# Folding a norm's chunks on VectorE before one sum on TensorE, and a new order of the setup

## The edit

Three things. In the attention, VectorE adds the chunks of each norm, and their squares, in bf16 down to one tile each; TensorE multiplies each by the matrix of 1/1024 once, two steps after the last addition. ScalarE no longer copies x1 to bf16 for ln2; VectorE adds the pairs from the f32 tile instead. The later steps move by one, and the eight tiles of squares lie in `sq`, `meanb`, `rstd` and `var`. In the experts, the pair sums of n1 and n2 are added up on VectorE too, and TensorE sums once per half, behind the first chunk of the following projection. In the setup, the steps of both halves form one sequence, distributed anew: the four steps with the keys and values run in one block between two products, `synL` is loaded in two parts, the weights of the modulation are spread, `mwv` is asked for later and `mwo` after the `eqT` weights instead of before, and x waits for the last part of `kT`.

The diff, cut to its core:

```diff
-            def stat(key, i, n, mean_rhs, sq_rhs, bm, bq):
-
-                if i == 0:
-                    claim(bm, key + ("mean",))
-                    claim(bq, key + ("meansq",))
-                if mean_rhs is not None:
-                    t.matmul(P[bm][:], sums[:], mean_rhs[0], start=i == 0, stop=mean_rhs[1])
-                t.matmul(P[bq][:], sums[:], sq_rhs, start=i == 0, stop=i == n - 1).then_inc(
-                    S["mm"], C.sig("mm", key + ("stat", i)))
+            def stat(key, bm, bq, mean, square):
+
+                claim(bm, key + ("mean",))
+                claim(bq, key + ("meansq",))
+                t.matmul(P[bm][:], sums[:], mean, start=True, stop=True)
+                t.matmul(P[bq][:], sums[:], square, start=True, stop=True).then_inc(
+                    S["mm"], C.sig("mm", key + ("stat",)))
+
+            def half_stat(hh, nm):
+                t.wait_ge(S["dve"], C.at("dve", (hh, nm, "folded")))
+                stat((hh, nm), 6, 7, xb[:, 0, :], sq[:, 0, :])
+                frees[6] = ("act", (hh, nm, "mb")) if nm == "lna" else ("dve", (hh, nm, "sub", 7))
+                frees[7] = ("dve", (hh, nm, "var"))
...
-                        if s == 25:
-                            frees[6] = ("act", (hh, "lna", "mb"))
-                            frees[7] = ("dve", (hh, "lna", "var"))
-                    if 31 <= s <= 38:
-                        fc = s - 31
-                        t.wait_ge(S["act"], C.at("act", (hh, "ln2", "sq", fc)))
-                        stat((hh, "ln2"), fc, 8, (xb[:, fc % 4, :], fc == 7), sq[:, fc % 4, :], 6, 7)
-                        if fc == 7:
-                            frees[6] = ("dve", (hh, "ln2", "sub", 7))
-                            frees[7] = ("dve", (hh, "ln2", "var"))
+                    if s == 28:
+                        half_stat(hh, "lna")
+                    if s == 41:
+                        half_stat(hh, "ln2")
...
-            a = attention(0)
+            a = itertools.chain(attention(0), attention(1))
             product("m0", kT, "qT", range(1), a, 0, None, True)
-            product("m0", kT, "qT", range(1, 2), a, 8)
+            product("m0", kT, "qT", range(1, 2), a, 0)
             whole_weight("cwv")
-            whole_weight("synL")
-            product("f1t", cwv, synL, range(2), a, 0)
+            part_weight("synL", 0)
+            product("f1t", cwv, synL, range(1), a, 8)
+            part_weight("synL", 1)
+            product("f1t", cwv, synL, range(1, 2), a, 2)
             t.wait_ge(S["act"], C.at("act", "silc"))
-            modulation(0, 16)
-            run(a, 5)
+            modulation(0, 8)
             column("wkb", of_whole(kT), "bq", 8)
+            column("t1c", of_whole(cwv), "bs", 8)
             key_constant()
             bias_rows()
-            column("t1c", of_whole(cwv), "bs", 8)
+            t.wait_ge(S["act"], C.at("act", ("f1t", 1, 7)))
+            product("m2", f1t, "cwo", range(1), a, 0, synL)
+            modulation(8, 16)
+            product("m2", f1t, "cwo", range(1, 2), a, 4, synL)
             run(a, 4)
+            modulation(16, 24)
             ahead("mwv")
-            t.wait_ge(S["act"], C.at("act", ("f1t", 1, 7)))
-            product("m2", f1t, "cwo", range(1), a, 8, synL)
-            modulation(16, 24)
-            product("m2", f1t, "cwo", range(1, 2), a, 8, synL)
-            ahead("mwo")
+            run(a, 7)
             whole_weight("mwv")
             product("e1t", mwv, "eqT", range(1), a, 8)
-            modulation(24, 40)
-            product("e1t", mwv, "eqT", range(1, 2), a, 7)
+            modulation(24, 32)
+            product("e1t", mwv, "eqT", range(1, 2), a, 8)
+            ahead("mwo")
+            modulation(32, 40)
             column("t1m", of_whole(mwv), "be", 8)
-            a = attention(1)
             whole_weight("mwo")
             t.wait_ge(S["act"], C.at("act", ("e1t", 1, 7)))
-            product("e2t", mwo, e1t, range(2), a, 13)
+            product("e2t", mwo, e1t, range(1), a, 7)
+            product("e2t", mwo, e1t, range(1, 2), a, 7)
             column("t2m", of_whole(mwo), "t1m", 8)
+            t.wait_ge(S["act"], C.at("act", ("e2t", 1, 7)))
+            product("m1", e2t, "c1", range(1), a, 7)
             run(a, 4)
-            t.wait_ge(S["act"], C.at("act", ("e2t", 1, 7)))
-            product("m1", e2t, "c1", range(4), a, 31)
+            product("m1", e2t, "c1", range(1, 4), a, 24)
...
-                def norm_stat(nm, p):
+                def norm_stat(nm):
 
                     for n in range(2):
-                        t.wait_ge(S["dve"], C.at("dve", (q, nm, "pair", p, n)))
+                        t.wait_ge(S["dve"], C.at("dve", (q, nm, "folded", n)))
                         bm, bq = (6, 7) if n == 0 else (4, 5)
-                        stat((q, nm, n), p, 4, (xb[:, n, :], p == 3), xb[:, 2 + n, :], bm, bq)
-                        if p == 3:
-                            frees[bm] = ("act", (q, nm, n, "mb"))
-                            frees[bq] = ("dve", (q, nm, n, "var"))
+                        stat((q, nm, n), bm, bq, xb[:, n, :], xb[:, 2 + n, :])
+                        frees[bm] = ("act", (q, nm, n, "mb"))
+                        frees[bq] = ("dve", (q, nm, n, "var"))
...
+                def fold(nm, buf, what, pairs):
+
+                    for to, other in pairs:
+                        done((hh, nm, what, to))
+                        done((hh, nm, what, other))
+                        v.tensor_tensor(buf(to), buf(to), buf(other),
+                                        ALU.add).then_inc(S["dve"], sig((hh, nm, what, to)))
+                    C.value["dve", (hh, nm, "folded")] = C.now["dve"]
+
+                def fold_squares(nm, last, pairs):
+
+                    if last is not None:
+                        v.wait_ge(S["act"], C.at("act", (hh, nm, "sq", last)))
+                    for to, other in pairs:
+                        if (to, other) in SQUARES_FOLDED:
+                            for c in (to, other):
+                                done((hh, nm, "sq fold", c))
+                        v.tensor_tensor(square(to), square(to), square(other),
+                                        ALU.add).then_inc(S["dve"], sig((hh, nm, "sq fold", to)))
+                    C.value["dve", (hh, nm, "folded")] = C.now["dve"]
...
+                    if s in (32, 34, 36, 38):
+                        p = (s - 32) // 2
+                        for fc in (2 * p, 2 * p + 1):
+                            done((hh, "x1", fc))
+                        v.tensor_tensor(xb[:, p, :], xh[:, 2 * p, :], xh[:, 2 * p + 1, :],
+                                        ALU.add).then_inc(S["dve"], sig((hh, "ln2", "xb", p)))
+                    if s == 34:
+                        fold_squares("ln2", 1, [(0, 1)])
+                    if s == 35:
+                        fold("ln2", pair_sum, "xb", [(0, 1)])
+                    if s == 36:
+                        fold_squares("ln2", 3, [(2, 3), (0, 2)])
+                    if s == 38:
+                        fold_squares("ln2", 5, [(4, 5)])
+                    if s == 39:
+                        fold("ln2", pair_sum, "xb", [(2, 3), (0, 2)])
+                        fold_squares("ln2", 7, [(6, 7), (4, 6), (0, 4)])
+                    if s == 42:
                         variance("ln2", "msq")
...
-                def pair(nm, p, n):
-
-                    if p:
-                        v.wait_ge(S["mm"], C.at("mm", (q, nm, n, "stat", p - 1)))
-                    v.tensor_tensor(xb[:, n, :], z[:, 2 * p, half(n)], z[:, 2 * p + 1, half(n)],
-                                    ALU.add).then_inc(S["dve"], sig((q, nm, "pair sum", p, n)))
-                    v.tensor_tensor(xb[:, 2 + n, :], sq[:, 2 * n, :], sq[:, 2 * n + 1, :],
-                                    ALU.add).then_inc(S["dve"], sig((q, nm, "pair", p, n)))
+                def pair(nm, p):
+
+                    for n in range(2):
+                        out = stmp[:, n, :] if p else xb[:, n, :]
+                        v.tensor_tensor(out, z[:, 2 * p, half(n)], z[:, 2 * p + 1, half(n)],
+                                        ALU.add).then_inc(S["dve"], sig((q, nm, "pair sum", p, n)))
+                        out = sq[:, 2 * n, :] if p else xb[:, 2 + n, :]
+                        v.tensor_tensor(out, sq[:, 2 * n, :], sq[:, 2 * n + 1, :],
+                                        ALU.add).then_inc(S["dve"], sig((q, nm, "pair", p, n)))
+                    if p == 0:
+                        return
+                    for n in range(2):
+                        done((q, nm, "pair sum", p, n))
+                        v.tensor_tensor(xb[:, n, :], xb[:, n, :], stmp[:, n, :],
+                                        ALU.add).then_inc(S["dve"], sig((q, nm, "sum", p, n)))
+                        done((q, nm, "pair", p, n))
+                        v.tensor_tensor(xb[:, 2 + n, :], xb[:, 2 + n, :], sq[:, 2 * n, :],
```

(197 more changed lines are left out.)

59 lines of the change are left out of this document (25 added, 34 removed).

## The program it belongs to

```python
def _layernorm(x, axis=-1, eps=1e-5):
    m = jnp.mean(x, axis=axis, keepdims=True)
    v = jnp.var(x, axis=axis, keepdims=True)
    return (x - m) / jnp.sqrt(v + eps)
...
    # attention: one head of 1024, no softmax, band of 256 positions
    qkv = x @ W_qkv + b_qkv
    q, k, v = jnp.split(qkv, 3, axis=-1)
    scores = jnp.einsum('bid,bjd->bij', q, k) / np.sqrt(C * ATTN_SPAN)
    scores = scores * _band_mask(T, ATTN_SPAN, x.dtype)[None, :, :]
    out = jnp.einsum('bij,bjd->bid', scores, v)
    return _layer_norm(out, ln_w, ln_b)
...
    # ffn: four experts, the best two weighted
    e0 = jax.nn.silu(x @ sw_w1) * (x @ sw_w3) @ sw_w2
    eq = x @ me_eq_w + me_eq_b
    sym = (eq @ me_wv + me_bv) @ me_wo + me_bo
    e1 = jax.nn.gelu(sym @ me_c1w + me_c1b, approximate=False) @ me_c2w + me_c2b
    syn = x @ ce_syn_w + ce_syn_b
    attn = (syn @ ce_wv + ce_bv) @ ce_wo + ce_bo
    h2 = _layer_norm(syn + attn, ce_n1g, ce_n1b)
    ff = jax.nn.relu(h2 @ ce_f1w + ce_f1b) @ ce_f2w + ce_f2b
    h2 = _layer_norm(h2 + ff, ce_n2g, ce_n2b)
    e2 = h2 @ ce_gen_w + ce_gen_b
    e3 = jax.nn.gelu(x @ ml_w1 + ml_b1, approximate=False) @ ml_w2 + ml_b2
...
    # the layer: x is (8, 4096, 1024); sa, ca, ga, sb, cb, gb come of silu(c) @ wmod
    h = _layernorm(x, axis=-1) * (1 + ca) + sa
    x = x + ga * attn(h, W_qkv, b_qkv, ln_w, ln_b)
    h = _layernorm(x, axis=-1) * (1 + cb) + sb
    x = x + gb * ffn(h, ...)
```

## The kernel as it stood

| | |
|---|---|
| time, median of 3 runs | 4131.46 us (lowest 4122.3) |
| profiled execution | 4137.11 us; its span on the slowest core 4135.3 us |
| spans of the 8 cores | 4101.9 to 4135.3 us |
| TensorE matmul busy | 4018.1 us (97%) |
| VectorE busy | 1361.4 us (33%) |
| ScalarE busy | 1121.9 us (27%) |
| chain that ended last | TensorE 95%, DMA 4% |
| TensorE busy in 0 to 360 us / from 360 us on | 275.24 us of 360 / 3742.82 us of 3770 |
| granted TensorE clock in 20 us windows, 20 to 300 us / from 300 us on | 0.50 to 0.92 / 1.00 |

### Profiler output for the unedited kernel

One profiled execution on the slowest core, in us unless ns is written; L12 is line 12 of the kernel. 1 busy time (PEld: TensorE's weight loads), 2 busy tenths in 40 slices (PEclk: granted clock), 3 DMA queues, 4 the chain that ended last, 5 costly groups with the idle time before them and its releaser, 6 DMA issues.

```text
span 4135.3 us, 54435 instructions; the slowest of 8 cores (4101.9 to 4135.3 us)
## 1 busy us (share of the span) xinstructions
PE 4018.1 (97%) x20052; PEld 1852.3 (45%) x20052; DVE 1361.4 (33%) x2601; ACT 1121.9 (27%) x1724; POOL 317.6 (8%) x601
## 2 busy tenths in 40 slices
PE   7959999999999999999999999999999999999999
PEld 3425444444444444444444444444444444444444
DVE  0323335253141425253142335253133223231342
ACT  2224423232222223233231123333231120032301
POOL 1010000000000000000000000000000000000000
PEclk8779999999999999999999999999999999999999
DMA  9593755434454645434445645433444744334443
GB/s 167 103 197 68 194 92 122 82 103 77 76 95 82 170 77 128 82 103 76 77 73 96 178 81 124 82 107 72 77 72 77 166 84 72 82 73 76 71 82 77
DMA packets 123708, 412.88 MB, mean 100 GB/s; under 512 B 11577, under 2 KB 23229, under 8 KB 121022
## 3 DMA queue, kind: packets, MB, share of 16 engines
q0 software_dynamic: 89552, 318.81, 42.7%
q1 hardware_dynamic: 31072, 81.79, 5.5%
q10 hardware_dynamic: 2830, 8.81, 0.7%
HBM read 636.92 MB, written 49.28 MB: 166 GB/s over the span
## 4 chain that ended last, share of the span: by engine, by line
PE 95%; DMA 4%; issue 0%; POOL 0%; DVE 0%; ACT 0%; another core or an unknown queue 0%; DVEq 0%; POOLq 0%; ACTq 0%
PE p L286 53%; PE p L584 27%; PE p L653 5%; PE p L420 5%; DMA wring<-wv 2%; PE p L296 1%; DMA wring<-eqT 1%; PE p L295 1%; PE p L370 1%; DMA acc<-kT 1%; PE p L450 0%; POOL wring L1353 0%; PE p L547 0%; PE p L528 0%; PE p L345 0%
## 5 line engine op out<-in xcount | busy, mean ns | idle before, releaser
L286 PE MATMUL p<-hbuf,wring 128*128 128x512 bf16 x7680 | 1687.7, 380 | 16.8 <-DMA wring<-w 13.7
L286 PEld LDWEIGHTS p<-hbuf,wring 128*128 128x128 bf16 x7680 | 749.2, 98 | 920.2 <-issue 30.3
L584 PE MATMUL p<-u,wring 128*128 128x512 bf16 x5120 | 1115.2, 379 | 0.0
L584 PEld LDWEIGHTS p<-u,wring 128*128 128x128 bf16 x5120 | 501.0, 98 | 604.1
L841 ACT ACTIVATE u<-p,vecs_s 128x512 bf16<-128x512 f32 x384 | 263.5, 690 | 924.6 <-PE p L286 924.6
L1270 DVE TENSOR_TENSOR u<-stmp,p 128x512 bf16<-128x512 bf16 x256 | 176.1, 688 | 768.8 <-PE p L286 661.8
L865 ACT ACTIVATE stmp<-p 128x512 bf16<-128x512 f32 x256 | 153.2, 598 | 715.6 <-PE p L286 642.3
L286 PE MATMUL p<-xz,wring 128*128 128x512 bf16 x1536 | 332.8, 379 | 0.0
L1153 DVE TENSOR_TENSOR gtmp<-p,grow 128x512 f32<-128x512 f32 x192 | 132.8, 692 | 534.3 <-PE p L584 529.8
L1156 DVE SCALAR_TENSOR_TENSOR gtmp<-p,vecs_s,grow 128x512 f32<-128x512 f32 x192 | 144.1, 751 | 468.3 <-PE p L584 354.6
L1135 DVE SCALAR_TENSOR_TENSOR acc<-gtmp,dcols,acc 128x512 f32<-128x512 f32 x384 | 283.3, 743 | 0.0
(11 more groups left out here) (158 smaller groups left out, 2236.9 us busy)
## 6 DMA issues: line engine op xcount, KB each, us to landing
wring<-w POOLq DMA_DIRECT2D x192, 512.0 KB, 7.2
wring<-ml POOLq DMA_DIRECT2D x128, 512.0 KB, 5.2
wring<-m_sc POOLq DMA_DIRECT2D x80, 512.0 KB, 3.7
wring<-f POOLq DMA_DIRECT2D x64, 512.0 KB, 5.2
wring<-c POOLq DMA_DIRECT2D x40, 512.0 KB, 5.2
xz<-x_fm SPq DMA_DIRECT2D x32, 512.0 KB, 6.9
wring<-wv POOLq DMA_DIRECT2D x32, 512.0 KB, 10.1
x_sc<-xz SPq DMA_DIRECT2D x8, 2048.0 KB, 7.6
```

What stands on the lines that cost most here:

```text
L286: m = t.matmul(p[:, cols], lhs(k), rhs(k), start=k == 0, stop=k == n - 1)
L584: m = t.matmul(p[:], w[:, k, :], u[:, k, half(n)], start=k == 0, stop=k == 15)
```

## Forecast, written ahead of the run

The prediction took TensorE to bound the kernel and summed 4131 - 88 + 10 - 25 = 4028 us. It predicted 4026 us, with a range of 3990 to 4064 us.

## Measured

The kernel now needs 2.5% less time.

The kernel after takes 4022.5 us (median of four runs). Against the kernel before it is 0.9748 of the time, with a 95% interval of 0.9724 to 0.9771: faster by about 104 us.

The account below looks back on a forecast made before the run.

Parts of the forecast that it names:

- The reading behind it: Whole kernel: TensorE, busy 97% of the span, bounds it; work given to VectorE, busy 33%, costs only where TensorE must wait.
- The first term: Sums over features in attention and experts: 400 fewer matmuls at 0.22 us each were to save 88 us.
- comes off the time nearly whole: Whole kernel: work taken off TensorE was to shorten the time by nearly its full amount.
- The second term: Tails of the experts' norms: TensorE was to wait 1 to 2 us in each of eight norms, some 10 us lost.
- In the attention, two steps of about 3.5 us hide the folds: Attention norms: two steps of about 3.5 us were to cover VectorE's folds.
- The third term: Setup: asking for eqT first was to remove its 41.8 us wait, part returning as other waits; net gain 25 us.
- stood behind mwo: Setup: the 41.8 us wait for eqT was put down to its place behind mwo, which waits for m2.
- keep the queues full for most of the setup: Setup: loads were taken to fill the queues, so part of the gain returns as waits for mwv and modulation weights.
- wait for mwv: Setup: mwv, asked for later, was to bring back part of the removed eqT wait; no separate size given.

## Review

### Why the prediction was right in its sum, and wrong in two of its terms

The prediction said 4026 us, from 88 us saved by 400 fewer matmuls, 10 us lost at the tails of the experts' norms, and 25 us gained by the setup's order (103 us in all; from the 4131 us that it started at, its terms give 4028 us). The measured time is 4022.5 us, for 4126 us before: 104 us less.

**The main cause is the 400 matmuls that TensorE no longer runs.** With them put back alone, as repeats over the same tiles, the kernel takes 4099.7 us: 77.2 of the 104 us. The reading behind it held: TensorE is busy for 97% of the span, and the 144 us of busy time that VectorE took on instead cost nothing that can be measured (with the matmuls and the setup's old order both put back, so that only the folds remain, the ratio to the kernel before is 0.9991, from 0.9977 to 1.0004).

**The first term was mis-sized: 77 us, not 88.** The step that failed took every matmul at the 0.22 us of an unbroken stream, "comes off the time nearly whole", the setup included. In the long stretch of the experts the price is 0.212 us (300 matmuls, 63.5 us, a median over the cores). In the setup and the first experts' stage it is 0.166 us (100 matmuls, 16.6 us), since TensorE there waits for loads, and work that it does meanwhile is partly free: with the repeats in place its wait for modulation weights was 3.4 instead of 13.9 us on the same core.

**The second term failed: the tails of the norms do not lose 10 us in all.** The waits are there, 4.2 us for the folds in seven waits at the experts' norms, but none over 0.7 us, where 1 to 2 us in each of eight norms were forecast. And the forecast took "In the attention, two steps of about 3.5 us hide the folds" for the setup too, where a step is one group of eight matmuls, or half of one: there TensorE waits once, 7.3 us, for the folds of ln2. What the terms left out is that 16.3 us of waits for weights in the experts shrink to 1.7 us with the folds alone. The net of it all is not clear of noise: with only the folds left the kernel is 3.4 us ahead of the kernel before on the slowest core (4122.7 for 4126.2 us) and 2.3 us behind it on the median core (4115.1 for 4112.8 us). The cause of the shorter waits stays open.

**The third term was right in size: 23.4 us.** With the setup's old order put back alone the kernel takes 4045.9 us, and the whole difference lies ahead of the experts' first gated output. The wait for the weights eqT is the largest that went (35.8 us with the old order, 6.9 us with the new one). But the reason given, that eqT "stood behind mwo", is not enough. With mwo alone asked for one product later, the wait for eqT went too (41.8 to 5.1 us), and the kernel before gained only 5 us: the load of mwo, still waiting for m2, now stood in the queue ahead of six loads of modulation weights, and the wait for these rose from 7.8 to 37.8 us. What the whole order does is to keep transfers running: in the 40 us in which the DMA engines stood at shares of 0.11 and 0.09 before, they stand at 1.06 and 1.00 after. (The forecast took the loads to keep the queues full for most of the setup.) Which of its moves brings how much was not separated. And no wait for mwv came, which the forecast feared; the waits for synL and modulation weights in the kernel after, 19.1 and 12.6 us, are there with the old order too (18.2 and 14.2 us). What came with the new order is 10.7 us of waits for ScalarE and VectorE, 0.4 us with the old one, which no term had.

So the sum came out within 4 us partly by luck: two errors of about 10 us nearly cancel. The first term had 11 us too much, and the second lost 10 us that no run shows. Only the third term was right by itself, and its size was an estimate that the reason given for it does not bear out.

### What to carry to other kernels

Work taken off the busiest engine is worth its full price only in the stretches where that engine is what the others wait for; in a stretch that waits for loads take less (here 0.166 instead of 0.212 us a matmul), so price the stretches apart. A wait for a load names the load that came late, not the time lost: look for the earlier stretch in which the transfers stood still, and expect a load that still waits for the same work to pass its wait on to what now stands behind it. When a change has several parts, undo each and then all: here 77 us for the matmuls and 23 us for the order add up to the 100 us of both together, and leave some 3 us, within the noise, for the folds. The sum of the prediction, right by two errors, could not have shown that.

### What the runs showed of the hardware

Two cores of the kernel before ran its setup at a lower clock than their neighbours in the profiled run. Core 4 and then core 6, of the same die, in the same window (busy us, with counts, of TensorE, its weight loads, VectorE, ScalarE and GpSimd, then TensorE's granted clock, the share of the DMA engines, GB/s):

```profile
140.00:160.00 20.00, 20.00 (x114) 9.20 (x113) 5.06 (x8) 1.19 (x2) 2.10 (x4) 0.81 1.04 167
```

```profile
140.00:160.00 20.00, 19.87 (x150) 11.25 (x150) 5.82 (x11) 3.37 (x6) 1.05 (x2) 1.00 1.03 175
```

Core 4 was granted 0.81, with TensorE busy for all of the 20 us; core 6 was granted 1.00, with TensorE busy for 19.87 us. Core 5, the slowest of the profiled run, is like core 4: 0.81 in the windows from 140 to 180 us. That level lies between 1.2 GHz (0.50, seen where TensorE idled) and 2.4 GHz (1.00). On core 5 a group of eight matmuls took 2.10 us there, and 1.73 us later. What set the level off is not shown: both cores had waited for their first loads and then ran matmuls with hardly a pause, but so had core 6. Cores 4 and 5 started the experts at 431.8 and 438.7 us, the other six between 415.9 and 425.9 us. The time of this run owes little to it, since core 6, without it, ended at 4130.9 us, 4.4 us ahead of core 5.

The Trainium skill, "TensorE: Matmul & The Clock Gate", section "Seeing it yourself", tells of a limiter that takes a whole die to 13/16 of the clock, 1.95 GHz, once three of its cores run dense matmuls, and holds it while the load lasts. The level agrees, 0.81. In the profiled runs the rest does not: two cores of a die had it and their neighbours had not, and from 600 to 3900 us all eight cores of either kernel run dense matmuls at 1.00, as core 4 of the kernel after does:

```profile
600.00:3900.00 3300.00, 3271.80 (x15447) 1504.44 (x15753) 1246.63 (x2409) 866.88 (x1298) 255.22 (x483) 1.00 0.47 95
```
